# The last layer of a four-layer graph network: order of its first tiles, its banks, its residual and its last half

**Profiler page.** The page is one execution under the profiler, slowest core; times in us unless marked ns, Lnnn a source line. Parts: engine busy times, 40 slices in busy tenths (PEclk is TensorE's granted clock), DMA queues, the critical chain, the costliest instruction groups (busy, mean ns, idle before and its releaser), DMA issues.

```text
span 810.6 us, 13178 instructions
## 1 busy us (share of the span) xinstructions
PE 759.2 (94%) x3654; PEld 565.6 (70%) x3654; DVE 611.7 (75%) x1585; ACT 565.5 (70%) x1229; POOL 242.5 (30%) x299
## 2 busy tenths in 40 slices
PE   6799999999999999999997899999599999999985
PEld 3566666666666657888545567667488888888874
DVE  2577777868787866777787978643897998999994
ACT  6786777867768684665854943651389898989883
POOL 0110000000000000000202742391456786868751
PEclk9899999999999999999998999999899999999998
DMA  8523010102000000000000000010001110110001
GB/s 296 206 88 94 2 53 0 52 6 72 0 0 0 1 0 1 0 0 1 1 1 0 1 1 1 1 52 27 1 0 40 46 48 14 52 39 27 14 27 39
DMA packets 22974, 26.44 MB, mean 33 GB/s; under 512 B 1168, under 2 KB 18832, under 8 KB 22928
## 3 DMA queue, kind: packets, MB, share of 16 engines
q1 hardware_dynamic: 22928, 25.90, 9.4%
HBM read 17.50 MB, written 4.19 MB: 27 GB/s over the span
## 4 chain that ended last, share of the span: by engine, by line
PE 34%; DVE 11%; ACT 8%; issue 7%; POOL 1%; DVEq 0%; ACTq 0%; POOLq 0%
PE psS L1113 7%; PE psO L678 6%; PE psS L1198 6%; PE psS L1144 3%; PE psT L614 3%; DVE arena L800 2%; ACT H L1306 2%; PE psS L640 1%; DVE arena L793 1%; ACT arena L701 1%; ACT arena L1308 1%; PE psB L598 1%; PE psT L1123 1%; ACT arena L759 1%; DVE bnst L1483 1%
## 5 line engine op out<-in xcount | busy, mean ns | idle before, releaser
L678 PE MATMUL psO<-arena 128*128 128x256 f32 x496 | 119.1, 383 | 6.5 <-ACT arena L727 4.8
L341 PE MATMUL psO<-arena 128*128 128x512 f32 x256 | 120.2, 593 | 0.0
L448 ACT COPY arena<-psT 128x512 f32<-128x512 f32 x128 | 69.0, 590 | 61.1 <-PE psT L325 61.0
L678 PEld LDWEIGHTS psO<-arena 128*128 128x128 f32 x496 | 89.8, 190 | 22.9 <-issue 9.3
L701 ACT ACTIVATE arena<-arena,negmax 128x1024 f32<-128x1024 f32 x64 | 75.1, 1174 | 31.4 <-DVE negmax L800 31.4
L519 DVE SCALAR_TENSOR_TENSOR arena<-psS,G 128x1024 f32<-128x1024 f32 x64 | 77.8, 1216 | 23.6 <-PE psS L292 22.1
L972 POOL TENSOR_SCALAR negmax<-rowmax 128x1 f32<-128x1 f32 x64 | 12.5, 195 | 261.4 <-DVE rowmax L525 261.4
L800 DVE CUSTOM_DVE_ANT_0 arena<-arena,G 128x1024 f32<-128x1024 f32 x64 | 89.1, 1392 | 0.0
L525 DVE CUSTOM_DVE_ANT_0 arena<-psS,arena 128x1024 f32<-128x1024 f32 x64 | 78.4, 1225 | 11.2 <-DVE arena L519 8.8
L614 PE MATMUL psT<-ident,arena 128*128 128x128 f32 x512 | 67.3, 275 | 8.1 <-ACT arena L759 6.6
L453 ACT ACTIVATE arena<-arena,negmax 128x1024 f32<-128x1024 f32 x64 | 74.5, 1165 | 0.0
(11 more groups left out here) (190 smaller groups left out, 1507.7 us busy)
## 6 DMA issues: line engine op xcount, KB each, us to landing
arena<-xt_dram SPq DMA_DIRECT2D x8, 512.0 KB, 3.9
X<-adj_dram SPq DMA_DIRECT2D x4, 1024.0 KB, 10.5
X<-adjt_dram SPq DMA_DIRECT2D x4, 1024.0 KB, 12.2
X<-x_dram SPq DMA_DIRECT2D x8, 512.0 KB, 4.3
arena<-X SPq DMA_DIRECT2D x8, 512.0 KB, 2.9
out_dram<-arena SPq DMA_DIRECT2D x16, 256.0 KB, 2.3
wl2S<-wl_dram SPq DMA_DIRECT2D x1, 192.0 KB, 8.9
w1tS<-w1t_dram SPq DMA_DIRECT2D x1, 128.0 KB, 10.9
```

Source lines behind the costliest of these rows:

```text
L341: mm = nc.tensor.matmul(psO[:], hN[:, q, m, 0:C], PT[:, hq, m, :], start=(m == 0), stop=(m == NT - 1))
L678: mm = nc.tensor.matmul(o, hN[:, q, m, 0:C], PT[:, pair // 2, m, pair % 2 * 2 * P:(pair % 2 + 1) * 2 * P], start=(m == 0), stop=(m == NT - 1))
```

**Starting point.**

- median of 3 runs: 809.67 us (808.41 to 809.72)
- profiled execution's own time: 812.39 us
- its span: 810.6 us
- TensorE matmul busy: 759.2 us (94%)
- VectorE busy: 611.7 us (75%)
- ScalarE busy: 565.5 us (70%)
- GpSimd busy: 242.5 us (30%)
- last layer's first exponential starts: 572.4 us
- its last exponential starts: 791.3 us

**Computes.**

```python
Wh = jnp.einsum('bnf,fo->bno', h, W)
s1, s2 = Wh @ a[:Fout, 0], Wh @ a[Fout:, 0]
e = s1[:, :, None] + s2[:, None, :]
e = jnp.where(e >= 0, e, 0.2 * e)
e = jnp.where(adj_matrix[None] == 0, -jnp.inf, e)
attention = jax.nn.softmax(e, axis=-1)
h_prime = jnp.einsum('bij,bjo->bio', attention, Wh)
...
x = _layernorm(x + L3(x, adj, W, a))
```

**Change tried.** On ScalarE the first four exponentials of batch 0 are mixed with the copies of its first steps. GpSimd's residual sum moves from steps 3 and 7 to 2 and 6. In the last batch, pairs 1 and 2 get banks of their own (two of `psS[0]`), and pair 3 goes to `psO`. The last four tiles are ended by pairs: turned back into `psT`, and summed, normalized and stored two at a time.

```diff
--- before.py
+++ after.py
@@ -211,7 +211,8 @@
             return sems
 
         A0 = att_semaphores("l0", "scores_done ht_ps hi_ok lo_ok")
-        A3 = att_semaphores("l3", "leak_done xt_ps xt_ok u_ok sb_ps sj_ok res_ok norm_act norm_dve")
+        A3 = att_semaphores("l3", "leak_done xt_ps xt_ok u_ok sb_ps sj_ok res_ok norm_act norm_dve fin_back "
+                            "fin_y fin_bn fin_mv fin_l fin_ln fin_step fin_nw")
         A3["out_ok"] = [sem(f"l3_out_ok{i}") for i in range(2)]
 
         block = ctx.enter_context(nc.Block())
@@ -577,10 +578,10 @@
             refine(dve, mv[:, h, 0:HT, 1], mv[:, h, 0:HT, 0], newt[:, h, :, 0:HT], rstd[:, h, 0:HT],
                    nbias[:, h, 0:HT], A["newt_step"], half_no, A["newt_done"])
 
-        def pair_bank(index, i):
-
-            if index == B and i == 3:
-                return psS[0][:, 0:2 * P]
+        def pair_bank(last, i):
+
+            if last and i in (1, 2):
+                return psS[0][:, (i - 1) * HN:(i - 1) * HN + 2 * P]
             return psO[:, i % 2 * 2 * P:(i % 2 + 1) * 2 * P]
 
         def last_pe(pe):
@@ -665,11 +666,14 @@
                         u = (r - 3) % NT
                         pair, part = u // 2, u % 2
                         bb, q = (b, p) if r >= 3 else (b - 1, 1 - p)
-                        o = pair_bank(k.index, pair)
+                        last = k.index == B or k.index == B - 1 and r >= 3
+                        o = pair_bank(last, pair)
                         if part == 0:
                             pe.wait_ge(A["pt_done"], bb * 16 + 4 * pair + 4)
-                            if k.index == B and pair == 3:
+                            if last and pair in (1, 2):
                                 pe.wait_ge(A["leak_done"], (B - 1) * NT)
+                            elif last and pair == 3:
+                                pe.wait_ge(A["ot_done"], bb * 4 + 1)
                             elif pair or k.prev:
                                 pe.wait_ge(A["ot_done"], bb * 4 + pair)
                             if pair == 0:
@@ -721,11 +725,11 @@
                 nc.scalar.activation(newt[:, h, 1, 0:HT], newt[:, h, 0, 0:HT], ACT.Exp,
                                      scale=-0.5).then_inc(A["lnexp_done"], 1)
 
-            def pair(b, i, index):
+            def pair(b, i, last):
 
                 act.wait_ge(A["pv_done"], b * 4 + i + 1)
                 nc.scalar.copy(OT[:, i // 2, i % 2 * 2 * P:(i % 2 + 1) * 2 * P],
-                               pair_bank(index, i)).then_inc(A["ot_done"], 1)
+                               pair_bank(last, i)).then_inc(A["ot_done"], 1)
 
             def values(b, q, n):
                 t0, t1 = 3 * n, min(3 * n + 3, NT)
@@ -745,9 +749,9 @@
                             act.wait_ge(A["u_ok"], b * NT)
                         nc.scalar.copy(SJ[1 - p], psS[1 - p][:]).then_inc(A["sj_ok"], 1)
                     if k.cur and r in (5, 7):
-                        pair(b, (r - 5) // 2, k.index)
+                        pair(b, (r - 5) // 2, k.index == B - 1)
                     if k.prev and r in (1, 3):
-                        pair(b - 1, 2 + r // 2, k.index)
+                        pair(b - 1, 2 + r // 2, k.index == B)
                     if k.prev and r in (2, 6):
                         ln_exp(b * 2 - 2 + r // 6, r // 6)
                     if k.prev and r == 0 or k.cur and r >= 1:
@@ -928,16 +932,15 @@
                 l3(Batch(i * 2 + 2, i + 1, 0, B), True)
             for b in range(B - 3, B):
                 l3(Batch(b, b // 2, b % 2, B), b < B - 2)
+            sp.wait_ge(A3["norm_done"], 2 * B - 1)
+            sp.dma_start(outv[:, (B - 1) * NT:(B - 1) * NT + HT, :], REG[3][6][:, 0]).then_inc(A3["out_ok"][0], 16)
+            for i in range(2):
+                sp.wait_ge(A3["norm_act"], i + 1)
+                sp.wait_ge(A3["norm_dve"], i + 1)
+                t0 = (B - 1) * NT + HT + 2 * i
+                sp.dma_start(outv[:, t0:t0 + 2, :], REG[3][6][:, 1, 2 * i:2 * i + 2]).then_inc(A3["out_ok"][1], 16)
             for h in range(2):
-                if h:
-                    sp.wait_ge(A3["norm_act"], 1)
-                    sp.wait_ge(A3["norm_dve"], 1)
-                else:
-                    sp.wait_ge(A3["norm_done"], 2 * B - 1)
-                sp.dma_start(outv[:, (B - 1) * NT + h * HT:(B - 1) * NT + (h + 1) * HT, :], REG[3][6][:, h]).then_inc(
-                    A3["out_ok"][h], 16)
-            for h in range(2):
-                sp.wait_ge(A3["out_ok"][h], 16 * (B + 1))
+                sp.wait_ge(A3["out_ok"][h], 16 * (B + 1 + h))
 
 
         @block.gpsimd
@@ -1038,8 +1041,8 @@
                         bound(k.b, k.p, r + 2, k.prev)
                     elif k.nxt:
                         bound(k.b + 1, 1 - k.p, r + 2 - NT, True)
-                    if k.prev and r in (3, 7):
-                        h = r // 7
+                    if k.prev and r in (2, 6):
+                        h = r // 6
                         pool.wait_ge(A3["y0_ok"], k.b * 2 - 1 + h)
                         alone(pool)
                         y = Y[:, h].rearrange("p t c -> p (t c)")
@@ -1229,7 +1232,16 @@
             pe.wait_ge(a_y, 2 * NT)
             l3(zeroth, range(1, NT))
             middle_batches(pe, B, l3)
-            after(pe, B, l3)
+            last = Batch(B, B // 2, 0, B)
+            l3(last, range(2))
+            for i in range(2):
+                pe.wait_ge(A3["ot_done"], 4 * B - 1 + i)
+                for t in range(2):
+                    tr = nc.tensor.transpose(psT[i][:, t * P:(t + 1) * P],
+                                             REG[3][5][:, 1, (2 * i + t) * P:(2 * i + t + 1) * P], ident[:])
+                tr.then_inc(A3["fin_back"], 1)
+                if i == 0:
+                    l3(last, (2,))
 
 
         @block.scalar
@@ -1337,20 +1349,31 @@
             act.wait_ge(rb_ok, B)
             x_turned(1, 0)
             l3(Batch(-1, -1, 1, B))
-            for r in range(HT):
-                if r == HT - 1:
-                    g_lnexp(1)
-                exponential(0, 0, r)
-            for r in range(NT):
-                l3(Batch(0, 0, 0, B), (r,), r >= HT)
+            exponential(0, 0, 0)
+            exponential(0, 0, 1)
+            l3(Batch(0, 0, 0, B), range(2), False)
+            exponential(0, 0, 2)
+            g_lnexp(1)
+            l3(Batch(0, 0, 0, B), (2,), False)
+            exponential(0, 0, 3)
+            l3(Batch(0, 0, 0, B), (3,), False)
+            for r in range(HT, NT):
+                l3(Batch(0, 0, 0, B), (r,))
                 last_norm(act, norm_act, 2, r, e_x4)
             middle_batches(act, B, l3)
-            l3(Batch(B, B // 2, 0, B), range(7))
-            act.wait_ge(A3["newt_done"], 2 * B)
-            alone(act)
-            for t in range(2):
-                n = norm_act(REG[3][6][:, 1, t, :], rstd[:, 1, t:t + 1], nbias[:, 1, t:t + 1])
-            n.then_inc(A3["norm_act"], 1)
+            l3(Batch(B, B // 2, 0, B), range(4))
+            for i in range(2):
+                ts = slice(2 * i, 2 * i + 2)
+                act.wait_ge(A3["fin_mv"], i + 1)
+                nc.scalar.activation(newt[:, 1, 0, ts], mv[:, 1, ts, 1], ACT.Ln, bias=epsc[:]).then_inc(A3["fin_l"], 1)
+                act.wait_ge(A3["fin_l"], i + 1)
+                nc.scalar.activation(newt[:, 1, 1, ts], newt[:, 1, 0, ts], ACT.Exp,
+                                     scale=-0.5).then_inc(A3["fin_ln"], 1)
+            for i in range(2):
+                t = 2 * i
+                act.wait_ge(A3["fin_nw"], i + 1)
+                alone(act)
+                norm_act(REG[3][6][:, 1, t, :], rstd[:, 1, t:t + 1], nbias[:, 1, t:t + 1]).then_inc(A3["norm_act"], 1)
 
 
         @block.vector
@@ -1536,21 +1559,41 @@
             middle_batches(dve, B, l3_later)
             l3(Batch(B, B // 2, 0, B), (0,))
             Y = REG[3][6]
-            for h in range(2):
-                if h:
-                    dve.wait_ge(A3["exp_done"], B * NT)
-                    nc.vector.reciprocal(rsum[:, HT:NT], sums[:, NT + HT:2 * NT]).then_inc(A3["rs_ok"], 1)
-                dve.wait_ge(A3["back_done"], 2 * B - 1 + h)
-                dve.wait_ge(A3["rs_ok"], 2 * B - 1 + h)
-                dve.wait_ge(A3["out_ok"][h], 16 * B)
-                half_rows(dve, A3, Y, B - 1, h)
-                half_stats(dve, A3, Y, 2 * B - 2 + h, h)
-                half_refine(dve, A3, 2 * B - 2 + h, h)
-            dve.wait_ge(A3["newt_done"], 2 * B)
-            alone(dve)
-            for t in range(2, HT):
-                n = norm_dve(Y[:, 1, t, :], rstd[:, 1, t:t + 1], nbias[:, 1, t:t + 1])
-            n.then_inc(A3["norm_dve"], 1)
+            dve.wait_ge(A3["back_done"], 2 * B - 1)
+            dve.wait_ge(A3["rs_ok"], 2 * B - 1)
+            dve.wait_ge(A3["out_ok"][0], 16 * B)
+            half_rows(dve, A3, Y, B - 1, 0)
+            half_stats(dve, A3, Y, 2 * B - 2, 0)
+            dve.wait_ge(A3["exp_done"], B * NT)
```

(29 more changed lines are left out.)

**After the run.** New time over old: 1.0034, so close to no change.

The changed kernel takes 811.61 us (median of 9 runs, 810.96 to 814.53) against 809.72 us (9 runs) before: ratio of the means 1.0034, 95% interval 1.002 to 1.0049. It is slower by about 2.7 us by the means (1.9 us by the medians), where 5.6 us less had been forecast. The profiled execution took 811.48 us itself, its span is 809.7 us.

A forecast was written before the change was run, and what follows sets the result against it. The prediction took TensorE, about 98% busy from 607 to 775 us, to bound the last layer. Its terms, 3 + 1.5 + 0.4 + 0.7 = 5.6 us, led from 809.67 to 804.1 us, range 801.5 to 807.2.

The forecast's parts named there:

- 3 us at the start of the layer: Last layer's start: earlier copy ends TensorE's wait; VectorE regains 1.78 + 0.71 us, unqueued exponentials add about 0.5 us.
- 1.5 us from the residual sum: Batches: sum ready one step earlier ends VectorE's 9.4 us of waits; most turns into slack, 1.5 us counted.
- 0.4 us from own banks: Layer's end: own banks remove the 0.78 us wait for a pair's copy; perhaps 0.4 us reaches the end.
- 0.7 us from the halved tail: Layer's end: halved rows, statistics, aggregation and norms save 0.6 us net, with the smaller store perhaps 0.7 us.
- The strongest rival of the prediction: Seven batches: earlier sum delays bounds or slows VectorE's reductions, 1.2 us each, about 812 us; slower by over 0.2%: 0.04.
- the two transposes ahead of the pair: Layer's end: two transposes' work put before the last pair; with the first half's refine-and-norm, costs about 1.1 us.
- the refine of the first two tiles: Layer's end: first half's refine-and-norm delays the second half; with two transposes' work, costs about 1.1 us.

The follow-up runs named there:

- the kernel with the short sum in steps 2 and 6: Kernel before, with the residual sum moved to steps 2 and 6 and cut to one tile of four in each half: 804.21 us, ratio 0.994.

**Why the prediction was wrong.**

The prediction was 804.1 us, from four terms: 3 us at the start of the layer, 1.5 us from the residual sum, 0.4 us from own banks and 0.7 us from the halved tail. The kernel took 811.61 us, 0.34% more than before (0.2 to 0.49%).

**The main cause is the residual sum, whose sign was wrong.** It was counted as 1.5 us less and made the kernel 4.6 us slower by itself. VectorE waited 9.4 us in eight waits for GpSimd's sum, and the prediction took it that one step earlier the sum would be ready. It forgot to ask what the sum itself waits for. In the kernel before, all 14 sums started 0.18 to 0.29 us after ScalarE's scaled rows were there, so none could start earlier. Moved up, the sum does not run earlier but stands at the head of GpSimd's queue, mostly for some 2.2 us at a time (37.1 us in 14 waits), and the bound (GpSimd's preparation of a coming tile's scores) that used to run in that time comes behind it. VectorE's waits stay at 9.3 us. They had another reason: seven of the eight stand where the sum took 1.82 to 2.31 us because a masking had started before it; in the six halves where the sum came first and took 1.27 us, VectorE didn't wait, but its masking took up to 2.29 us. And the bounds that end later reach into a masking on VectorE, in the half shown above 0.54 us, and it takes 1.61 instead of 1.22 us. A batch's maskings grow by 0.79 us and the batch by 0.80 us, from 27.23 to 28.03 us, with VectorE's idle time unchanged. Moving the sum alone made the kernel 4.6 us slower (2.9 to 6.3 us); putting it back in the changed kernel brought it from 811.61 to 807.20 us, 0.33% below the kernel before (0.22 to 0.45%).

**The other side was named, with too little weight.** The strongest rival of the prediction was that the sum holds GpSimd up or slows VectorE's reductions beside it, 1.2 us a batch in seven batches and 812 us in all. The kind was that, though it is the bounds behind the sum that slow the maskings; the size was 0.8 us a batch, and slower by over 0.2% had been given a chance of 4%. By the prediction's own terms this rival ends at 812.5 us, and at 814.0 us if the 1.5 us for the sum falls away too, so that its 812 us came near the 811.61 us measured is luck. The profile of before had the evidence for it: masking takes 1.22 us alone and 2.29 us beside GpSimd's sum and bound, and the sum takes 1.27 us free and 2.30 us beside a masking. The Trainium skill, page SBUF — State Buffer, section "SBUF: two separate sides", says that VectorE and GpSimd share a pair of ports under an exclusive lock: a VectorE operation with two SBUF inputs and a GpSimd operation that reads SBUF exclude each other, the first to start has the pair for its whole instruction, and the other fully blocks. By that rule a masking that starts before a bound has ended waits for the rest of the bound. The trace agrees but for a constant: bounds that end 0.31, 0.54, 0.72 and 0.79 us into a masking cost it 0.16, 0.39, 0.57 and 0.64 us, always about 0.15 us less than the overlap. Who started first was not always decisive: in one half of the kernel with the short sum in steps 2 and 6 the sum started 0.03 us ahead and was held up all the same. VectorE's scores (L793), with one operand in PSUM, stay at 1.25 to 1.29 us whatever GpSimd does.

**That TensorE is 98% busy was read as its limit.** The prediction held that TensorE bounds the layer and that what the other engines give back turns into slack, since TensorE has so little idle time. But 0.8 us a batch more on VectorE went in full into the batch, and TensorE's busy time from 607 to 775 us fell from 163.9 to 160.7 us. And a residual sum over one tile of four, on GpSimd alone and in its old place, shortened each batch from 27.23 to 26.09 us; only there TensorE was busy for all of batches 2 to 6 (130.27 of 130.27 us). The same matmuls took 133.13 us of busy time in the kernel before, so its busy share counted about 0.6 us a batch that TensorE did not need, and its limit lay 1.15 us a batch below the measured time. Above that limit VectorE with GpSimd set the pace.

**The start was right in kind and too large.** The copy between the exponentials took away TensorE's wait of 6.58 us and VectorE's waits for the transposes, 2.49 us. But VectorE's norms of the third layer now ran more beside GpSimd's bounds and norms: their four groups took 7.40 us (1.17 + 2.36 + 1.97 + 1.90) instead of 6.16 us (1.17 + 1.11 + 1.82 + 2.06), and one masking took 1.42 instead of 1.22 us. 2.49 less 1.24 and 0.20 is 1.05 us, most of the 1.28 us by which batch 0 became shorter, and not 3. Of the whole kernel's time even that did not show: the start alone gave 1.0007 (0.9991 to 1.0023). TensorE's clock may be the reason. With the new start TensorE waits 2.87 and 2.14 us late in batch 0; in the profile of the changed kernel its matmuls then fell to the lower level, 1.2 of 2.4 GHz (eight took 2.96 instead of 1.97 us), as they did with the sum put back, where batch 1 took 27.78 us; with the start alone the clock stayed at full after waits as long and batch 1 took 26.68 us. The ten runs with the start alone point the same way (807.4 to 808.3 us at the higher mean clocks, 809.7 to 812.2 us at the lower), but whether that is the whole of it stays open, since one profile was taken of each kernel.

**The end was right and too small.** The prediction had 1.1 us for it, and the end alone gave 2.5 us (1.4 to 3.6). From the last exponential to the end the time fell from 19.33 to 16.95 us, in three pieces. The last pair's copy starts 0.83 us sooner after that exponential (9.32 instead of 10.15 us), of which the prediction had 0.4 less the two transposes ahead of the pair: TensorE no longer waits for the first pair's copy (0.78 us before) and is further on when the last tile comes. From the copy to the last norm's end it is 1.06 us less (5.33 instead of 6.39): the prediction charged the refine of the first two tiles in full against the last two, but it starts while ScalarE still has the last two's logarithm and exponential to do (804.55 beside 804.67 us). And the last store, of 128 KB instead of 256 KB, ends 2.31 us after the norm instead of 2.79 us, 0.48 us less, where 0.1 us was counted.

Run alone, the three parts gave +4.6 us (2.9 to 6.3) for the sum, +0.6 us (0.7 less to 1.9 more) for the start and -2.5 us (1.4 to 3.6 less) for the end, together the 2.7 us of the whole.

**What to carry to other kernels.**

Before moving an operation earlier on an in-order engine, look up what it waits for itself: if its input comes no earlier, it only blocks what stood ahead of it, and the moved operation's wait grows in the list of waits (here from 8.6 to 37.1 us). Where two engines slow each other's instructions, read the duration of the same instruction in each step of a batch, not its mean: 1.22, 1.61 and 2.29 us in one kernel show who ran beside it. An engine that is 98% busy need not be the limit: take away work from another engine and see whether the time falls. Parts of a change are worth timing alone; here one line hid the gain of the end.

**What the runs showed of the hardware.**

- Masking on VectorE and GpSimd's bounds and residual sum hold each other up as whole instructions: a bound takes 1.12 us free and 2.08 us when it starts 0.31 us after a masking. A masking is 1.22 us long with GpSimd idle; where a bound or sum that started earlier ends 0.31 to 1.20 us into it, it takes that overlap less about 0.15 us more (1.38 to 2.28 us).
- The other way round the sum took 1.27 us free and 2.30 us when it started 0.04 us after a masking, which itself took its free 1.21 us. A sum over a quarter of the columns took 0.46 us free and 1.55 us when it was held up: the delay is about the same, 1.03 and 1.09 us, because it is the masking's length and not its own.
- Which of the two is held up turns on some hundredths of a microsecond: with the sum started 0.07 us ahead of the masking, the sum took 1.27 us and the masking 2.29 us, but the short sum that started 0.03 us ahead by the timeline (686.47 and 686.50 us) was the one held up.
- After the same two waits of TensorE, 2.87 and 2.14 us, the granted clock fell in the profile of the changed kernel and stayed at full in that of the start alone; after 1.83 and 2.13 us it fell in a third.
